# Three late q/k units, three banks and half a LayerNorm: the first stage of a Mamba, FFN and attention kernel on one core

## Chip, cores and metric

One core of a Trainium2 chip. The metric is the device time of one execution in microseconds; lower is better. A value "before" is the median of several runs.

## What is computed

The input `x` has 16 sequences of 1024 tokens with 256 features, float32. Four residual branches follow one another, each on a LayerNorm of the current `x`:

```
x = x + mamba(layernorm(x))
x = x + ffn(layernorm(x))
x = x + attention(layernorm(x))
x = x + ffn(layernorm(x))
```

- `mamba`: `xz = x @ W_in` gives 512 channels `xc` and 512 gates `z`; `xc` goes through a causal convolution with 4 taps and a SiLU and becomes `u`; `u @ W_x` gives 16 + 16 state columns, from which `dt = clip(softplus(.. @ W_dt + b_dt))` and `Bp = .. @ W_Bp`; the recurrence `h = h * (1 - dt) + u * Bp` runs over the tokens; the output is `(h + D_param * u) * silu(z) @ W_out`.
- `ffn`: each block of 32 features is scaled and rounded to a 6-bit floating grid, then one 256 x 256 product and a bias.
- `attention`: causal, 16 heads of 16 features; `q`, `k` and `v` come from `x @ W_attn + b_attn`.

## The kernel before, in words

The kernel has two stages, one after the other. The first, with the code from L402 to L993, computes the Mamba branch, the first FFN and the q, k, v projections of every sequence, and stores q and k (split into three bfloat16 parts `hi`, `mid`, `lo`), v and the residual `x_mid` to DRAM. The second does the attention and the last FFN.

**Order.** The order on each engine is written out by hand: every engine has a function `body(s, ...)`, called once for each step s. Counting semaphores join the engines; `at(name, s, k)` is the count of `name` once k of its events of sequence s are through. Step s works on several sequences at a time: the front of sequence s (`in_proj`, convolution, state projections, scan), the back of s-1 (`out_proj`, LayerNorm 1, quantisation, `ffn1`, LayerNorm 2, q, k, v), the last q/k units of s-2 (`late`), and LayerNorm 0 of s+1 (`ahead`). Steps 0, 1 and 16 lack a part of this; steps 2 to 15 have all.

**Units.** Transposed activations are 128 features x 1024 tokens per chunk; a matmul writes 512 tokens, one PSUM bank. `in_proj` (L482) has 16 units: units 0 to 7 are `xc` (4 channel blocks x 2 halves), 8 to 15 are `z`. `qk` (L556) has 8 units: unit u is half u % 2 of part n = u // 2, with n one of q and k chunks. `project` (L454, matmul line L457) issues four matmul records per unit. `tile_pair` (L475) does two tiles of 128 tokens, for `out_proj` (L497), `ffn1` (L514) and `values`. `turn` (L465) transposes.

**PSUM banks before.** `X_BANK = (2, 0, 1)` for in_proj (unit u uses u % 3), `Y_BANK = (3, 4)` for `tile_pair`, `Z_BANK = (5, 6)` for the transposes, `S_BANK = 7` and `DT_BANK = (0, 1)`, `BP_BANK = (7, 2)` for the states, `QK_BANK = (0, 1, 2, 7, 0, 1, 7, 2)` for q/k. A bank is reused when its reader has counted: in_proj 0, 1 and 2 wait for the third, fifth and sixth `qk_rest` of sequence s-2 (L486), in_proj u from 3 on for `in_proj_read` u-3.

**TensorE's body (L589).** in_proj 0 to 3; the late q/k units 6 and 7, each ahead of out_proj 0 and 1; out_proj 2 and 3; in_proj 4 to 11; two halves of turn1, in_proj, ffn1, in_proj; state_in; turn0; state_out mixed with turn2; q/k units 0 to 3 mixed with values; q/k units 4 and 5.

**ScalarE's body (L726).** It empties in_proj's banks (`in_proj_read`, L662: for `xc` units two activations, L670 into `u_sb` and L677 into `xc_pad`), applies LayerNorms 0 and 1 (`apply`, L651), copies transposes out (`feature_major`, L658), SiLU (L682), state copy (L686), exp, log and decay of dt (L691, L696, L701), `qk_hi` (L710), `qk_mid` (L715) and v (L722). The step ends with `qk_hi(5)` and `qk_mid(2)`; the next one begins with `in_proj_read` 0 to 3.

**VectorE's body (L930).** conv of channel block 0 (L863, three taps); then for each out_proj unit: add into the residual (L871), a late `qk_rest` (L918) for u < 2, one tap of conv 1, LayerNorm statistics (L832); the small chain (L191 to L213, 17 small instructions) that turns statistics into scale and bias; `qk_lo(3)` (L924); quantisation of half 0 (L227 to L241), conv 2, quantisation of half 1, conv 3; the FFN adds (L878), LayerNorm 2 with its application (L840); `early` (L887, L891); statistics of the sequence ahead; and the tail (here without its tests of `front` and `back`):

```
for c in range(NC):
    scan(s, c)
    qk_rest(s - 1, (0, 1, 2, 4)[c])
    if c == 3: qk_rest(s - 1, 5)
    skip(s, c); gate(s, c)
    if c == 2: qk_rest(s - 1, 3); qk_lo(s - 1, 0)
qk_lo(s - 1, 1); qk_lo(s - 1, 2)
```

`qk_rest` takes what `hi` left out of the PSUM bank, and so frees it; `qk_mid(n)` on ScalarE waits for both `qk_rest` of part n, `qk_lo(n)` on VectorE waits for `qk_mid(n)`. out_proj 0 waits for the fourth gate.

**SyncE's body (L423).** The DMA queue: `parts(s-2, 3)` (three stores of 256 KB, each behind `qk_hi`, `qk_mid`, `qk_lo`), the store of `x_mid`, the load of x, the load ahead, `parts(s-1, 0 to 2)`, the store of v.

## Time and profile before

| | us |
|---|---|
| median of 3 runs | 4292.22 (4290.56 to 4296.9) |
| the profiled execution | 4291.48 |
| its span, first to last instruction | 4289.7 |
| TensorE / VectorE / ScalarE busy | 3790.2 / 3155.0 / 2454.7 |
| mean granted TensorE clock | 0.963 of full speed |

The span is 1.8 us shorter than the time of its execution. In the rows, PE is TensorE's matmuls, DVE is VectorE, ACT is ScalarE. A line of a timeline gives the start in us, the duration in us, engine, source line, operation, output and inputs, shape, and xN for N instructions merged into one line; in brackets stands how long the engine was idle before and what released it. The durations of neighbouring instructions overlap a little, so distances are read from start to start.

### The profile page before, as it was taken

Reading aid. Unit: us, or ns where it says so; the run is one execution under the profiler, and the core shown is the slowest. Engines: PE = TensorE matmul, PEld = TensorE weight load, DVE = VectorE, ACT = ScalarE, POOL = GpSimd, SP = SyncE. Lnnn points to the kernel's source line nnn. Section 1 sums busy time; section 2 is a strip of 40 time slices with the busy share of each in tenths; the row PEclk is TensorE's granted clock in tenths of the full one; section 3 lists DMA queues with packets and bytes.
Section 4 is the critical chain, followed back from the end, with each engine's and each line's share of the span. In section 5 each row is a group of like instructions: output and inputs, shape, how many; then the busy total and the mean of one; then the engine's idle time right before and its main releaser. Section 6 shows DMA issues by size and latency. Waiting matters only on the chain.

```text
span 4289.7 us, 69679 instructions
## 1 busy us (share of the span) xinstructions
PE 3790.2 (88%) x21960; PEld 1893.5 (44%) x21960; DVE 3155.0 (74%) x4793; ACT 2454.7 (57%) x4354; POOL 330.6 (8%) x523
## 2 busy tenths in 40 slices
PE   5888888888888884999999999999999999999995
PEld 2455554555555453333444444444444444444443
DVE  5887888888888876777776776776677677677653
ACT  4555566656666552466565665565565565566562
POOL 0000000000000000111111111111111111111110
PEclk8899999999999997899999999999999999999997
DMA  2122121122122125333333342343343233333301
GB/s 71 42 90 72 69 74 69 69 76 90 70 72 72 67 83 102 63 66 55 56 68 59 56 76 52 55 76 65 51 66 76 42 65 76 53 59 70 65 2 39
DMA packets 160055, 278.64 MB, mean 65 GB/s; under 512 B 26912, under 2 KB 77280, under 8 KB 151584
## 3 DMA queue, kind: packets, MB, share of 16 engines
q1 hardware_dynamic: 159776, 275.02, 28.1%
q8 instruction: 163, 2.67, 0.3%
q14 instruction: 116, 0.95, 0.1%
HBM read 172.18 MB, written 101.71 MB: 64 GB/s over the span
## 4 chain that ended last, share of the span: by engine, by line
PE 38%; DVE 10%; issue 9%; ACT 4%; DVEq 0%; ACTq 0%; DMA 0%; POOL 0%; SPq 0%; POOLq 0%
PE ps L1139 12%; PE ps L1100 8%; PE ps L1122 7%; DVE m_part L1391 4%; PE ps L1162 3%; PE ps L1178 3%; ACT prob L1296 2%; PE ps L1104 2%; PE ps L1148 1%; PE ps L1155 1%; DVE y_norm L1419 1%; ACT heads_sb L1304 1%; PE ps L1169 1%; PE ps L173 1%; DVE rec L1417 1%
## 5 line engine op out<-in xcount | busy, mean ns | idle before, releaser
L1296 ACT ACTIVATE prob<-ps 128x512 f32<-128x512 f32 (+1 forms) x2432 | 1335.0, 577 | 1031.5 <-PE ps L1122 1012.9
L1391 DVE TENSOR_REDUCE m_part<-ps 128x2 f32<-128x1024 f32 (+3 forms) x1280 | 1409.3, 1113 | 657.6 <-PE ps L1104 362.1
L1100 PE MATMUL ps<-k_stack,q_stack 96*128 96x512 bf16 (+3 forms) x3072 | 810.9, 334 | 86.0 <-DVE ps L1483 43.8
L1122 PE MATMUL ps<-q_stack,k_stack 128*128 128x512 bf16 (+3 forms) x3072 | 833.7, 329 | 41.6 <-ACT prob L1296 14.8
L1139 PE MATMUL ps<-prob,v_sb 128*17 128x512 f32 (+3 forms) x6144 | 649.4, 495 | 10.3 <-ACT heads_sb L1304 4.4
L1371 POOL TENSOR_SCALAR_AFFINE_SELECT prob<-prob 128x512 f32<-128x512 f32 x512 | 323.7, 637 | 3866.3 <-ACT prob L1296 3866.3
L457 PE MATMUL ps<-xt,w_in_sb 128*128 128x512 f32 x1024 | 497.7, 633 | 116.9 <-DVE rest L918 85.5
L1100 PEld LDWEIGHTS ps<-k_stack,q_stack 96*128 96x128 bf16 x3072 | 286.3, 99 | 590.4 <-issue 234.1
L1122 PEld LDWEIGHTS ps<-q_stack,k_stack 128*128 128x128 bf16 x3072 | 273.5, 97 | 391.0 <-ACT prob L1296 228.8
L1104 PE MATMUL ps<-mask_qk,ident_h 128*128 128x128 bf16 x2048 | 399.1, 223 | 0.0
L457 PEld LDWEIGHTS ps<-xt,w_in_sb 128*128 128x128 f32 x1024 | 198.4, 202 | 366.5 <-issue 240.6
L863 DVE SCALAR_TENSOR_TENSOR u_sb<-xc_pad,conv_sb,u_sb 128x1024 f32<-128x1024 f32 x192 | 245.9, 1282 | 4.0 <-ACT xc_pad L677 0.5
L457 PE MATMUL ps<-xt,w_attn_sb 128*128 128x512 f32 x512 | 240.2, 597 | 4.4 <-DVE rest L918 4.4
L475 PE MATMUL ps<-w_out_sb,ub_sb 128*128 128x256 f32 x1024 | 230.3, 384 | 11.3 <-DVE ub_sb L908 11.3
L475 PEld LDWEIGHTS ps<-w_out_sb,ub_sb 128*128 128x128 f32 x1024 | 197.2, 193 | 54.4 <-DVE ub_sb L908 14.5
L1104 PEld LDWEIGHTS ps<-mask_qk,ident_h 128*128 128x128 bf16 x2048 | 204.7, 100 | 37.5 <-issue 1.1
L670 ACT ACTIVATE u_sb<-ps,conv_sb 128x512 f32<-128x512 f32 x128 | 87.7, 685 | 233.4 <-PE ps L457 233.4
L1139 PEld LDWEIGHTS ps<-prob,v_sb 128*17 128x17 f32 x6144 | 102.9, 95 | 205.9 <-issue 127.9
L896 DVE TENSOR_TENSOR_SCAN ub_sb<-dt_sb,ub_sb 128x1024 f32<-128x1024 f32 x64 | 146.3, 2286 | 17.9 <-ACT dt_sb L701 17.9
L1162 PE MATMUL ps<-w_proj_sb,y_t 128*128 128x256 f32 x512 | 142.1, 401 | 7.3 <-ACT y_t L1309 7.3
L1178 PE MATMUL ps<-w_ffn_t,xt_c 128*128 128x256 f32 x512 | 134.1, 391 | 12.0 <-DVE x_b L1427 12.0
L475 PE MATMUL ps<-w_ffn_t,xt 128*128 128x256 f32 x512 | 130.0, 385 | 16.5 <-ACT xt L658 16.5
(138 smaller groups left out, 4143.4 us busy)
## 6 DMA issues: line engine op xcount, KB each, us to landing
parts_dram<-part SPq DMA_DIRECT2D x192, 256.0 KB, 2.0
q_stack<-parts_dram SPq DMA_DIRECT2D x384, 128.0 KB, 4.1
k_stack<-parts_dram SPq DMA_DIRECT2D x384, 128.0 KB, 6.6
v_dram<-v_aug SPq DMA_DIRECT2D x16, 1088.0 KB, 4.6
v_sb<-v_dram SPq DMA_DIRECT2D x16, 1088.0 KB, 5.4
x_ahead<-in_L_attn_a_x SPq DMA_DIRECT2D x16, 1024.0 KB, 5.2
x_res<-in_L_attn_a_x SPq DMA_DIRECT2D x16, 1024.0 KB, 7.4
mid_dram<-x_mid SPq DMA_DIRECT2D x16, 1024.0 KB, 5.0
```

What stands on the lines that cost most here:

```text
L457: last = nc.tensor.matmul(ps[:, bank, :], weight[:, k, :], act[:, k, half * BANK:(half + 1) * BANK], start=k == 0, stop=k == KC - 1)
L475: last = nc.tensor.matmul(cols, lhs[:, k, t * P:(t + 1) * P], weight[:, k, :], start=k == 0, stop=bias is None and k == chunks - 1)
L863: nc.vector.scalar_tensor_tensor(u_sb[:, c, :], xc_pad[:, c, j:j + T], conv_sb[:, c, j:j + 1], u_sb[:, c, :], ALU.mult, ALU.add).then_inc( ...
L1100: last = nc.tensor.matmul(out_cols, q_stack[0:STACK, h, qt * P:(qt + 1) * P], k_stack[0:STACK, h, seg * BANK:seg * BANK + w], start=True, ...
L1104: last = nc.tensor.matmul(out_cols[:, w - P:w], ident_h[:], mask_qk[:], start=False, stop=True)
L1122: last = nc.tensor.matmul(ps[:, E_BANK[x % 2], m * w:(m + 1) * w], k_stack[:, h, kb * P:(kb + 1) * P], q_stack[:, h, q0:q0 + w], start=Tru ...
L1139: last = nc.tensor.matmul(ps[32 * j:32 * j + HS + 1, W_BANK, q0:BANK], v_sb[:, par, kb, g * GH + j, :], prob[:, y % PROBS, j, 0:SET_W[i]], ...
L1162: nc.tensor.matmul(ps[:, O_BANK, 0:D], y_t[:, k, :], w_proj_sb[:, k, :], start=k == 0, stop=False)
L1178: nc.tensor.matmul(cols, xt_c[:, k, t * P:(t + 1) * P], w_ffn_t[:, k, :], start=k == 0, stop=False)
L1296: nc.scalar.activation(prob[:, y % PROBS, j * PACK[i]:(j + 1) * PACK[i], 0:w], ps[:, E_BANK[x % 2], 0:PACK[i] * w].rearrange("p (h q) -> p ...
L1371: nc.gpsimd.affine_select(out=prob[:, y % PROBS, :, 0:P], in_=prob[:, y % PROBS, :, 0:P], compare_op=ALU.is_ge, fill=0.0, base=0, pattern= ...
L1391: nc.vector.tensor_reduce(m_part[:, seg, j:j + heads, qt], src, axis=AX.X, op=ALU.max, negate=True).then_inc(sem["max_read"], 1)
```

## The change

In the first stage:

- in_proj's banks are (0, 1, 2) in place of (2, 0, 1); q/k's are (0, 1, 5, 6, 7, 5, 6, 7), where 5 and 6 are the transposes' banks. in_proj 0 and 1 wait for the first and second `qk_rest` of s-2 and for the last `dt_exp`, in_proj 2 for `ub_ready`.
- Three q/k units (5, 6, 7) are late, ahead of out_proj 0, 1 and 2, where units 6 and 7 were. TensorE does in_proj 0 to 4 ahead of them, not 0 to 3; ScalarE reads 0 to 4 first. `turn1` 0 and 1 wait for `qk_rest` of units 5 and 6 of the sequence before theirs.
- ScalarE's step ends with `qk_mid(1)`; `qk_hi(5)` and `qk_mid(2)` go to the next step. VectorE's `qk_rest` 3 and `qk_lo` 0 go from the scan loop's c = 2 to behind the loop; `qk_rest` 4 and `qk_lo` 1 follow them; `qk_lo(2)` goes behind the next small chain, ahead of `qk_lo(3)`.
- The first four tiles of LayerNorm 1 are applied by VectorE (`apply1`, ahead of the quantisation of half 0), tiles 4 to 7 by ScalarE as before, with a semaphore for each half. SyncE stores part 2 at the beginning of the next step but one, ahead of part 3.

```diff
-X_BANK = (2, 0, 1)
+X_BANK = (0, 1, 2)
-QK_BANK = (0, 1, 2, 7, 0, 1, 7, 2)
+QK_BANK = (0, 1, 5, 6, 7, 5, 6, 7)
+QK_LATE = (5, 6, 7)
...
@@ body of SyncE @@
                         if late:
+                            parts(s - 2, 2)
                             parts(s - 2, 3)
...
-                            for n in range(3):
+                            for n in range(2):
                                 parts(s - 1, n)
...
@@ in_proj of TensorE @@
-                            pe.wait_ge(sem["qk_rest"], at("qk_rest", s - 2, (3, 5, 6)[u]))
-                            name = ("ub_ready", "dt_exp", "dt_exp")[u]
-                            pe.wait_ge(sem[name], at(name, s, 0))
+                            if u < 2:
+                                pe.wait_ge(sem["qk_rest"], at("qk_rest", s - 2, u + 1))
+                                pe.wait_ge(sem["dt_exp"], at("dt_exp", s, 0))
+                            else:
+                                pe.wait_ge(sem["ub_ready"], at("ub_ready", s, 0))
                         else:
                             pe.wait_ge(sem["in_proj_read"], at("in_proj_read", s, u - 2))
-                        if u == 6:
-                            pe.wait_ge(sem["qk_rest"], at("qk_rest", s - 2, 8))
...
@@ state_out of TensorE @@
-                            pe.wait_ge(sem["in_proj_read"], at("in_proj_read", s, (14, 16)[v]))
+                            pe.wait_ge(sem["in_proj_read"], at("in_proj_read", s, (16, 15)[v]))
...
@@ body of TensorE @@
                         if front:
-                            for u in range(4):
+                            for u in range(5):
                                 in_proj(s, u)
                         for u in range(NU):
-                            if late and u < 2:
-                                qk(s - 2, 6 + u, front)
+                            if late and u < len(QK_LATE):
+                                qk(s - 2, QK_LATE[u], front)
                             if back:
                                 out_proj(s - 1, u)
                         if front:
-                            for u in range(4, 12):
+                            for u in range(5, 12):
                                 in_proj(s, u)
...
                             qk(s - 1, 4, front)
-                            qk(s - 1, 5, front)
...
@@ body of ScalarE @@
                         if front:
-                            in_proj_read(s, range(4))
+                            in_proj_read(s, range(5))
                         if late:
+                            qk_hi(s - 2, 5)
                             qk_hi(s - 2, 6)
+                            qk_mid(s - 2, 2)
                             qk_hi(s - 2, 7)
-                        if front:
-                            in_proj_read(s, (4,))
-                        if late:
                             qk_mid(s - 2, 3)
                         if front:
-                            in_proj_read(s, (5, 6))
-                        if back:
-                            apply(1, s - 1, range(4))
-                        if front:
-                            in_proj_read(s, (7,))
-                            silu_u(s, 0)
+                            in_proj_read(s, (5, 6, 7))
                         if back:
                             apply(1, s - 1, (4, 5))
+                        if front:
+                            silu_u(s, 0)
...
                             qk_hi(s - 1, 4)
                             qk_mid(s - 1, 1)
-                            qk_hi(s - 1, 5)
-                            qk_mid(s - 1, 2)
...
+                    def apply1(s, some):
+                        dve.wait_ge(sem["small1"], at("small1", s + 2, SMALL))
+                        dve.wait_ge(sem["turned2"], at("turned2", s - 1, NU))
+                        for t in some:
+                            nc.vector.tensor_scalar(xn[:, t, :], x_res[:, t, :], small1[:, 1, t:t + 1],
+                                                    small1[:, 0, t:t + 1], ALU.mult, ALU.add).then_inc(sem["applied1"], 1)
...
@@ body of VectorE @@
-                            if late and u < 2:
-                                qk_rest(s - 2, 6 + u)
+                            if late and u < len(QK_LATE):
+                                qk_rest(s - 2, QK_LATE[u])
...
                         if late:
+                            qk_lo(s - 2, 2)
                             qk_lo(s - 2, 3)
                         if back:
-                            quantise(dve, s - 1, "quant1", "applied1", xn, x_q, qs, 0)
+                            apply1(s - 1, range(TPH))
+                            quantise(dve, s - 1, "quant1", "applied1", TPH, xn, x_q, qs, 0)
...
                             if front:
                                 scan(s, c)
-                            if back:
-                                qk_rest(s - 1, (0, 1, 2, 4)[c])
-                            if back and c == 3:
-                                qk_rest(s - 1, 5)
+                            if back and c < 3:
+                                qk_rest(s - 1, c)
                             if front:
                                 skip(s, c)
                                 gate(s, c)
-                            if back and c == 2:
-                                qk_rest(s - 1, 3)
-                                qk_lo(s - 1, 0)
                         if back:
+                            qk_rest(s - 1, 3)
+                            qk_lo(s - 1, 0)
+                            qk_rest(s - 1, 4)
                             qk_lo(s - 1, 1)
-                            qk_lo(s - 1, 2)
```

## Rows read from the trace of the kernel before

**Rows 1.** The page: busy time and share of the span by engine.

```profile
PE 3790.2 (88%) x21960; PEld 1893.5 (44%) x21960; DVE 3155.0 (74%) x4793; ACT 2454.7 (57%) x4354; POOL 330.6 (8%) x523
```

**Rows 2.** Timeline of TensorE: one whole step, ahead of it and behind it other steps.

```profile
210.20 8.43 PE L457 MATMUL ps<-xt,w_in_sb 128*128 128x512 f32 x12 [5.03 <-DVE rest L918]
...
1004.40 7.11 PE L457 MATMUL ps<-xt,w_in_sb 128*128 128x512 f32 x12 [5.03 <-DVE rest L918]
...
1028.60 12.18 PE L457 MATMUL ps<-xt,w_in_sb 128*128 128x512 f32 x28
...
1042.18 1.98 PE L457 MATMUL ps<-xt,w_in_sb 128*128 128x512 f32 x4 [1.40 <-ACT z_sb L677]
...
1047.85 1.13 PE L475 MATMUL ps<-w_ffn_t,xt 128*128 128x256 f32 x4 [1.09 <-ACT xt L658]
...
1096.27 1.98 PE L457 MATMUL ps<-xt,w_in_sb 128*128 128x512 f32 x4 [1.43 <-DVE rest L918]
1103.28 7.33 PE L457 MATMUL ps<-xt,w_in_sb 128*128 128x512 f32 x12 [5.03 <-DVE rest L918]
...
1499.29 7.08 PE L457 MATMUL ps<-xt,w_in_sb 128*128 128x512 f32 x12 [4.98 <-issue]
```

**Rows 3.** Timeline of VectorE: the same step, up to the next restart.

```profile
1028.80 0.69 DVE L871 TENSOR_TENSOR x_res<-x_res,ps 128x512 f32<-128x512 f32 x1 [0.91 <-PE ps L475]
...
1033.55 1.23 DVE L924 TENSOR_TENSOR part<-rest,part 128x1024 bf16<-128x1024 f32 x1
1037.27 1.22 DVE L227 TENSOR_REDUCE qs<-xn 128x32 f32<-128x1024 f32 x1 [2.49 <-ACT xn L651]
...
1041.73 3.92 DVE L863 SCALAR_TENSOR_TENSOR u_sb<-xc_pad,conv_sb,u_sb 128x1024 f32<-128x1024 f32 x3
...
1064.97 2.67 DVE L840 TENSOR_SCALAR xn<-x_mid,small 128x256 f32<-128x256 f32 x8
...
1098.51 0.74 DVE L918 SCALAR_TENSOR_TENSOR rest<-ps,b_qk,part 128x512 f32<-128x512 f32 x1
1099.17 1.22 DVE L924 TENSOR_TENSOR part<-rest,part 128x1024 bf16<-128x1024 f32 x1
1100.30 2.28 DVE L896 TENSOR_TENSOR_SCAN ub_sb<-dt_sb,ub_sb 128x1024 f32<-128x1024 f32 x1
```

**Rows 4.** Timeline of ScalarE: the same step.

```profile
1005.04 1.06 ACT L715 ACTIVATE part<-rest 128x1024 bf16<-128x1024 f32 x1 [3.00 <-DVE rest L918]
1006.00 0.67 ACT L670 ACTIVATE u_sb<-ps,conv_sb 128x512 f32<-128x512 f32 x1
1006.57 0.59 ACT L677 ACTIVATE xc_pad<-ps 128x512 f32<-128x512 f32 x1
...
1035.16 2.07 ACT L651 ACTIVATE xn<-x_res,small 128x256 f32<-128x256 f32 x4
...
1045.69 1.06 ACT L682 ACTIVATE u_sb<-u_sb 128x1024 f32<-128x1024 f32 x1 [0.67 <-DVE u_sb L863]
...
1099.29 1.06 ACT L715 ACTIVATE part<-rest 128x1024 bf16<-128x1024 f32 x1 [3.01 <-DVE rest L918]
```

**Rows 5.** Timeline of VectorE: end of the first step, start of the next.

```profile
114.43 2.29 DVE L896 TENSOR_TENSOR_SCAN ub_sb<-dt_sb,ub_sb 128x1024 f32<-128x1024 f32 x1
116.75 1.28 DVE L901 SCALAR_TENSOR_TENSOR ub_sb<-u_sb,d_sb,ub_sb 128x1024 f32<-128x1024 f32 x1
118.07 1.23 DVE L908 TENSOR_TENSOR ub_sb<-ub_sb,z_sb 128x1024 f32<-128x1024 f32 x1
...
144.13 1.22 DVE L227 TENSOR_REDUCE qs<-xn 128x32 f32<-128x1024 f32 x1 [3.43 <-ACT xn L651]
```

**Rows 6.** Timelines of TensorE in step 1 and of VectorE in step 16.

```profile
119.35 16.42 PE L475 MATMUL ps<-w_out_sb,ub_sb 128*128 128x256 f32 x64 [7.81 <-DVE ub_sb L908]
...
1620.81 1.22 DVE L924 TENSOR_TENSOR part<-rest,part 128x1024 bf16<-128x1024 f32 x1
1623.04 1.22 DVE L227 TENSOR_REDUCE qs<-xn 128x32 f32<-128x1024 f32 x1 [1.01 <-ACT xn L651]
```

More of the change, by code:

```diff
@@ L214, in small_chain, with quantise @@
             assert k[0] == SMALL
-        def quantise(dve, s, name, applied, xn, x_q, qs, half, parts=range(4)):
+        def quantise(dve, s, name, applied, n_applied, xn, x_q, qs, half, parts=range(4)):
             tiles = slice(half * TPH, (half + 1) * TPH)
@@ L225, in quantise @@
             if 0 in parts:
-                dve.wait_ge(sem[applied], at(applied, s, (half + 1) * TPH))
+                dve.wait_ge(sem[applied], at(applied, s, n_applied))
                 nc.vector.tensor_reduce(sc, v, axis=AX.X, op=ALU.max, apply_absolute_value=True).then_inc(sem[name], 1)
@@ L446, in _ @@
                     body(n_seq, front=False, ahead=False)
+                    parts(n_seq - 1, 2)
                     parts(n_seq - 1, 3)
@@ L510, in turn1 @@
                         else:
-                            pe.wait_ge(sem["feature_major2"], at("feature_major2", s - 1, u + 3))
+                            pe.wait_ge(sem["qk_rest"], at("qk_rest", s - 1, u + 6))
                         turn(u, xn).then_inc(sem["turned1"], 1)
@@ L523, in state_in @@
                         pe.wait_ge(sem["u_ready"], at("u_ready", s, NC))
-                        pe.wait_ge(sem["ub_ready"], at("ub_ready", s, 0))
+                        pe.wait_ge(sem["qk_rest"], at("qk_rest", s - 1, 0))
                         for c in range(NC):
@@ L558, in qk @@
                         n, half = divmod(u, 2)
-                        pe.wait_ge(sem["feature_major2"], at("feature_major2", s, 2 * half + 2))
-                        if u >= 4:
-                            pe.wait_ge(sem["qk_rest"], at("qk_rest", s, (1, 2, 4, 3)[u - 4]))
-                            if u == 7 and front:
-                                pe.wait_ge(sem["in_proj_read"], at("in_proj_read", s + 2, 4))
+                        pe.wait_ge(sem["feature_major2"], at("feature_major2", s, (2, 4, 3, 4, 2, 4, 2, 4)[u]))
+                        if u in QK_LATE:
+                            pe.wait_ge(sem["qk_rest"], at("qk_rest", s, u - 2))
                         else:
                             pe.wait_ge(sem["qk_rest"], at("qk_rest", s, 0))
-                            if front:
-                                name = ("dt_exp", "dt_exp", "ub_ready", "ub_ready")[u]
-                                pe.wait_ge(sem[name], at(name, s + 1, (7, 8, 8, 7)[u]))
+                            if front and u < 2:
+                                pe.wait_ge(sem["dt_exp"], at("dt_exp", s + 1, u + 7))
+                            if front and u == 4:
+                                pe.wait_ge(sem["ub_ready"], at("ub_ready", s + 1, 7))
                         col = (n % 2) * D + (n // 2) * P
@@ L640, in _ @@
                     body(n_seq, front=False, ahead=False)
-                    qk(n_seq - 1, 6, False)
-                    qk(n_seq - 1, 7, False)
+                    for u in QK_LATE:
+                        qk(n_seq - 1, u, False)
                 @block.scalar
@@ L651, in apply @@
                             nc.scalar.activation(dst[:, t, :], src[:, t, :], ACT.Identity, bias=small1[:, 0, c:c + 1],
-                                                 scale=small1[:, 1, c:c + 1]).then_inc(sem[f"applied{r}"], 1)
+                                                 scale=small1[:, 1, c:c + 1]).then_inc(sem[("applied0", "applied1_late")[r]], 1)
                     def feature_major(r, s, some):
@@ L822, in _ @@
                     body(n_seq, front=False, ahead=False)
+                    qk_hi(n_seq - 1, 5)
                     qk_hi(n_seq - 1, 6)
+                    qk_mid(n_seq - 1, 2)
                     qk_hi(n_seq - 1, 7)
@@ L990, in _ @@
                     body(n_seq, front=False, ahead=False, ahead2=False)
-                    qk_rest(n_seq - 1, 6)
-                    qk_rest(n_seq - 1, 7)
+                    for u in QK_LATE:
+                        qk_rest(n_seq - 1, u)
+                    qk_lo(n_seq - 1, 2)
                     qk_lo(n_seq - 1, 3)
@@ L1438, in quant3 @@
                     def quant3(s, half, parts):
-                        quantise(dve, s, "quant3", "applied3", xn_c, xq_c, qs_c, half, parts)
+                        quantise(dve, s, "quant3", "applied3", (half + 1) * TPH, xn_c, xq_c, qs_c, half, parts)
                     def add3(s, par, u, bank=O_BANK):
```

5 lines of the change are left out of this document (2 added, 3 removed).

## The prediction

> **What bounds the kernel now.** I read the page first: TensorE is busy for 88% of the span and VectorE for 74% [rows 1], so no engine is full, and what counts is who waits for whom. The change lies in the first stage; the second gets the same code and the same data, and I cost it at nothing. From step 2 on, the first stage repeats a body. Its clearest mark is a wait of TensorE: after the first unit of a step's input projection it stands 5.03 us for VectorE's `rest` (L918), then runs on with units 1, 2 and 3. I call this the restart. There are 14 of them, from 210.20 to 1499.29, one every 1289.09/13 = 99.2 us; the step read below goes from 1004.40 to 1103.28 [rows 2].
>
> The timelines of the three engines show one closed loop, with hardly any slack. From the restart TensorE runs without a gap through three in_proj units, two q/k units and four out_proj units until 1028.60, that is 24.20 us. VectorE takes the last out_proj result at 1028.80, runs the statistics and the small chain until 1033.55, then one `lo` (L924), then waits 2.49 us for ScalarE's LayerNorm, and starts the quantisation (L227) at 1037.27. After it comes conv 2 at 1041.73; ScalarE's SiLU at 1045.69 waited 0.67 us for exactly that, and TensorE's ffn1 at 1047.85 waited 1.09 us for the copy behind the SiLU [rows 2 to 4]. From there the way leads through ffn1, the state projections and the decays to VectorE's tail: scan, `rest`, skip and gate for each channel block. In the tail, `rest` of unit 3 starts at 1098.51, and the restart comes 4.77 us later, when `rest` of unit 4 is through [rows 2, 3]. A time change counts where it moves one of these links.
>
> **The restart, which decides.** Before, units 1 and 2 of in_proj wait for banks that q/k units 4 and 5 filled. Afterwards in_proj 0, 1 and 2 go to banks 0, 1, 2, whose last readers (`rest` 0 and 1, behind scans 0 and 1, and the `early` products) are done by then, and q/k unit 5 leaves TensorE's tail. So q/k ends one unit earlier than 1094.84 (1096.27 less the wait of 1.43 [rows 2]); a unit of four matmuls costs (12.18 - 0.16)/7 = 1.72 us, so it ends at 1093.1, and three in_proj units are through by 1098.3. But bank 0 comes round again with in_proj 3, which waits for ScalarE's read of unit 0. Ahead of that read ScalarE's queue has `qk_mid(1)`, which waits for `qk_rest` of unit 3, and VectorE now issues this only after the scan, skip and gate of block 3. `lo` 0 is put behind it too. The time from the old start of `rest` 3, which scan 3 now takes:
> - scan 2.32, skip 1.32, gate 1.15 (1.23 less the usual overlap of 0.08), as in the first step, where no `rest` stands between them: 4.79 [rows 5];
> - `rest` 3 to the start of `qk_mid`: 0.78 [rows 3, 4];
> - `qk_mid` to the read behind it: 0.96; the two activations of read 0: 0.57 + 0.59; wake-up 0.04: together 2.12 [rows 4].
>
> That is 7.7 us (4.79 + 0.78 + 2.12 = 7.69) in place of 4.77: **the restart comes 2.9 us later**. What follows it has the same length as before: five units (in_proj 3 and 4, q/k 5, 6 and 7, where it was in_proj 1 to 3 and q/k 6 and 7) and four out_proj. The third late q/k unit is hidden in no gap, but another in_proj unit has gone ahead to pay for it. out_proj 0's own wait (gate 3, at 4.8) is no longer last. The later reads find their units done: read 1 ends 1.2 us after read 0, while TensorE is still at unit 3. So all 2.9 us reach the small chain.
>
> **Between small chain and quantisation.** Before: 3.72 us from `lo` to quantisation (1033.55 to 1037.27). Afterwards two `lo` of 1.13 (1099.17 to 1100.30) and four tiles of LayerNorm on VectorE, at 2.67/8 = 0.33 each as in the second LayerNorm: 2.26 + 1.34 + about 0.05 for the semaphore = 3.65 us [rows 3]. The wait for ScalarE is gone, and the work that takes its place is as long. I count 0. ScalarE is rid of 2.07 us there [rows 4], and TensorE has one in_proj unit less before turn1 and should lose its wait of 1.40 at 1042.18 [rows 2]; both end ahead of the quantisation, so neither shortens the loop. The second half of the LayerNorm stays on ScalarE and is due only after conv 2. If ScalarE were late there, conv 2's 3.9 us are the cover; without it the quantisation of half 1 would wait.
>
> **SyncE's queue.** The store of q/k part 2 moves past the stores of `x_mid` and loads of x: three stores of 256 KB, each waiting for `hi`, `mid`, `lo` 2. `lo` 2 and 3 are out 2.3 us after the small chain, some 25 us before LayerNorm 2 is applied (1064.97 [rows 3]), which directly follows the residual1 that the next entry needs. If they were late, the load of x behind them would be too; it has until the next step's first add. Part 2's buffer is next written at the end of the step. 0 on the path. The bank choices for state_out wait for reads 15 and 16 in place of 14 and 16; the state copy behind read 16 is later than either: 0.
>
> **The clock.** After the wait TensorE runs at the lower of its two levels (1.2 GHz, granted 0.5) for a while: the three units of the restart take 7.08 to 8.43 us where 3 x 1.72 + 0.16 = 5.32 would do, a loss of 1.8 to 3.1, mean 2.0 [rows 2]. The new wait is longer, 1098.3 to 1106.2 = 7.9 us. The nearest row is step 1's out_proj after 7.81 us of idleness: 16.42 us for four units [rows 6]. An out_proj unit at full clock costs (24.20 - 6.95 - 2 x 1.72)/4 = 3.45 [rows 2], four 14.0, so the loss is 2.4. Bounds: loss 0 (-2.0 a step) and 3.1 (+1.1). As the rows of both kinds overlap, I take half of the difference between 2.4 and 2.0: **+0.2 a step**.
> The Trainium skill (TensorE: Matmul & The Clock Gate, section on HAM oscillation) says that a burst which follows each idle wait starts cold, every time, and prices it at half of the throttled time; that speaks against a change that leaves one long wait per step, and by that rule the sum is the forecast's, and the lower bound of 0 is out. The trace agrees: all 14 restarts lose.
>
> **First and last step.** In body 1 the restart term does not arise (no q/k in the tail before it, and out_proj waits for the gate, 7.81 us [rows 6]), and no `lo` stands after the small chain: VectorE waited 3.43 us for ScalarE and now works 1.37 instead: -2.1 [rows 5]. In the last body there is no in_proj: the gate comes 3.0 earlier (`rest` 3 and `lo` 0, 1.79, and `rest` 4 and 5, 0.74 each less overlaps [rows 3], leave), the third late unit adds 1.7, and 3.6 us in place of 2.2 (1623.04 less 1620.81) lie before the quantisation [rows 6]: about +0.1.
>
> **Sum:** 14 x (2.9 + 0.2) = 43.4; less 2.1, plus 0.1: 41.4 us. The profiled execution took 4291.48 us, so 4332.9; the median of the runs is 4292.22, 0.7 above it. **4333 us**, 1.0% slower. About 0.2% (9 us) is what a measurement can tell from no change.
>
> **Rivals.**
> - *TensorE runs through (faster).* If read 0 were not held, in_proj 3 and 4 and q/k 5 would follow at once, and out_proj would start at gate 3, 4.8 after the anchor; its end with q/k 6 and 7 is 4 x 3.45 + 2 x 1.72 = 17.2 later, at 22.0 against 4.77 + 24.20 = 29.0 now. -7.0 a step, x14 = -98: 4191 us with the -2 of the first step. It decides once `qk_mid(1)` ends before out_proj 0 may start, that is once `rest` 3 is done by 3.0 after the anchor instead of 5.5. The Trainium skill (Perfetto Trace Analysis, Identifying the Most-Contended Engine) would have one close the gaps of the busiest engine first, which argues for this case. For it speaks that the 5.03 and 1.43 us waits vanish by name; against it the program order on ScalarE, which waited 3.01 us at 1099.29 for the same `rest` 3 already [rows 4]. Chance 6%.
> - *No change: the loop went through TensorE's own order.* If ffn1 were set by TensorE's queue and not by the quantisation, one in_proj unit less (1.72) and the lost wait (1.40) would pay the 2.9 back: -0.2 + 0.2, in all 4290 us. Against it: the releasers at 1045.69 and 1047.85 [rows 2, 4]. Chance 6%. That the change does not do what it says, with banks refilled only where they were, has the same result and is in these 6%.
> - *The clock no longer falls.* Forecast less 14 x 2.2: 4302 us, still slower. Chance 6%.
> - *The clock stays low longer, and a second wait opens (ScalarE's applications late for half 1).* 14 x 1 more: 4347. Chance 10%.
> - Forecast as above, with half a microsecond a step of error either way (7 us) and the clock's usual scatter: 72%.
>
> **Numbers.** The range must leave out the two cases at 6% and little more: from 4300 to 4350. Slower by over 0.2% holds the forecast and both clock cases: 0.87 of their 0.88, as the third case lies so near the bound. Same 0.06, faster 0.07.
>
> **What would show it.** In the profile afterwards: TensorE's wait for `rest` gone from L457, in its place about 8 us of waiting for ScalarE's `xc_pad` once a step; restarts 102.3 us apart (99.2 + 3.1); ScalarE waiting for `rest` some 8 us ahead of `qk_mid(1)` where it waited 3; no wait of the quantisation for ScalarE. I am wrong if steps are 99 us or less apart, if in_proj 3 follows in_proj 2 at once, or if the time from the last out_proj to the quantisation is not 8.4 us.

## The result, and the profile after

The changed kernel takes 4340.29 us (median of 4 runs, 4336.3 to 4348.24), the kernel before 4291.67 on the same chip: ratio 1.0113 [1.0096, 1.0131]. The profiled executions took 4342.73 and 4291.48 us. By the medians that is 48.6 us more, by the profiled pair 51.2; the prediction had 41.4. Line numbers are those of each kernel's own code: the matmul of `project` is L457 in the kernel before and L460 in the kernel after.

The page first. TensorE's instructions are as many as in [rows 1], VectorE has 64 more and ScalarE 64 fewer: 16 steps of four LayerNorm tiles. No engine has become full.

```profile
PE 3798.8 (88%) x21960; PEld 1899.4 (44%) x21960; DVE 3177.5 (73%) x4857; ACT 2422.4 (56%) x4290; POOL 329.1 (8%) x523
```

The timeline of TensorE, of the kernel after, one step, with the first and the last restart around it:

```profile
211.07 6.18 PE L460 MATMUL ps<-xt,w_in_sb 128*128 128x512 f32 x8 [7.90 <-ACT xc_pad L678]
...
1017.37 5.31 PE L460 MATMUL ps<-xt,w_in_sb 128*128 128x512 f32 x12
1030.64 6.00 PE L460 MATMUL ps<-xt,w_in_sb 128*128 128x512 f32 x8 [7.96 <-ACT xc_pad L678]
...
1055.44 12.39 PE L460 MATMUL ps<-xt,w_in_sb 128*128 128x512 f32 x28
...
1074.66 1.13 PE L478 MATMUL ps<-w_ffn_t,xt 128*128 128x256 f32 x4 [3.09 <-ACT xt L659]
...
1133.04 6.00 PE L460 MATMUL ps<-xt,w_in_sb 128*128 128x512 f32 x8 [7.96 <-ACT xc_pad L678]
...
1542.69 5.97 PE L460 MATMUL ps<-xt,w_in_sb 128*128 128x512 f32 x8 [7.96 <-ACT xc_pad L678]
```

Compare with [rows 2]. The waits of 5.03 and 1.43 us for `rest` are gone. Three in_proj units run through (1017.37, x12, 5.31 us), then TensorE stands 7.96 us for the `xc_pad` of read 0, and two units follow (x8). There are again 14 restarts, from 211.07 to 1542.69, one every 1331.62/13 = 102.43 us.

The timeline of VectorE, of the kernel after, from scan 3 of one step to the quantisation in the next body:

```profile
1022.90 2.28 DVE L900 TENSOR_TENSOR_SCAN ub_sb<-dt_sb,ub_sb 128x1024 f32<-128x1024 f32 x1
1025.22 1.28 DVE L905 SCALAR_TENSOR_TENSOR ub_sb<-u_sb,d_sb,ub_sb 128x1024 f32<-128x1024 f32 x1
1026.55 1.23 DVE L912 TENSOR_TENSOR ub_sb<-ub_sb,z_sb 128x1024 f32<-128x1024 f32 x1
1027.69 0.74 DVE L922 SCALAR_TENSOR_TENSOR rest<-ps,b_qk,part 128x512 f32<-128x512 f32 x1
...
1055.64 0.69 DVE L875 TENSOR_TENSOR x_res<-x_res,ps 128x512 f32<-128x512 f32 x1 [0.25 <-PE ps L478]
...
1060.38 2.36 DVE L928 TENSOR_TENSOR part<-rest,part 128x1024 bf16<-128x1024 f32 x2
1062.66 1.38 DVE L849 TENSOR_SCALAR xn<-x_res,small 128x256 f32<-128x256 f32 x4
1064.08 1.22 DVE L228 TENSOR_REDUCE qs<-xn 128x32 f32<-128x1024 f32 x1
```

Skip and gate of block 3 now stand between scan 3 (1022.90) and `rest` 3 (1027.69). Later, where [rows 3] had one `lo` and a wait for ScalarE, two `lo` (1060.38, 2.36) and four LayerNorm tiles (1062.66, 1.38) lie ahead of the quantisation at 1064.08, with no wait among them.

The timeline of ScalarE, of the kernel after, beside it:

```profile
1028.47 1.06 ACT L716 ACTIVATE part<-rest 128x1024 bf16<-128x1024 f32 x1 [7.79 <-DVE rest L922]
1029.43 0.67 ACT L671 ACTIVATE u_sb<-ps,conv_sb 128x512 f32<-128x512 f32 x1
1030.00 0.59 ACT L678 ACTIVATE xc_pad<-ps 128x512 f32<-128x512 f32 x1
...
1072.50 1.06 ACT L683 ACTIVATE u_sb<-u_sb 128x1024 f32<-128x1024 f32 x1 [3.82 <-DVE u_sb L867]
```

Here is why the restart comes later, in three rows: `qk_mid(1)` (1028.47) waited 7.79 us for `rest` 3, and read 0 (1029.43 and 1030.00), which has had its data since in_proj 0 ended, stands behind it in ScalarE's queue. TensorE's restart at 1030.64 is the end of that read.

Where the 51.3 us of the two spans lie, by the start of the second stage (the memset of `q_stack` on VectorE, 1680.88 before and 1723.80 after):

```
part                                    before     after      measured  predicted
to the first restart                     210.20     211.07       +0.9      +0.8 (2.9 - 2.1)
13 steps                                1289.09    1331.62      +42.5     +40.3 (13 x 3.1)
last restart to the end of stage 1       181.59     181.11       -0.5      +0.3 (0.2 + 0.1)
first stage                             1680.88    1723.80      +42.9     +41.4
second stage                            2608.82    2617.20       +8.4      0
```

The second stage is the same code in all kernels here; its length is the span less the start of that memset. In the profiled executions of the changed kernel and of the twelve experiments below it took 2604.0 to 2617.4 us, and the one execution of the kernel before, 2608.8, lies within that. So 8.4 us is within that scatter, and not a cost that the profiles show to belong to the change.

### The profile page after: what moved, and what is told of

Same layout as the page of the kernel before. It is cut to its first block, busy times and chain, and to the rows that moved or that the text cites. A ratio compares the mean times of both kernels' runs of the same rounds, so it can differ in the third digit from the quotient of the medians.

```text
span 4341.0 us, 69691 instructions
## 1 busy us (share of the span) xinstructions
PE 3798.8 (88%) x21960; PEld 1899.4 (44%) x21960; DVE 3177.5 (73%) x4857; ACT 2422.4 (56%) x4290; POOL 329.1 (8%) x523
## 4 chain that ended last, share of the span: by engine, by line
PE 37%; DVE 10%; issue 9%; ACT 4%; DVEq 0%; ACTq 0%; DMA 0%; POOL 0%; SPq 0%; POOLq 0%
PE ps L1143 11%; PE ps L1104 8%; PE ps L1126 6%; DVE m_part L1395 4%; PE ps L1166 3%; PE ps L1182 3%; ACT prob L1300 2%; PE ps L1108 2%; PE ps L1152 1%; PE ps L1159 1%; DVE y_norm L1423 1%; ACT heads_sb L1308 1%; PE ps L1173 1%; PE ps L174 1%; DVE rec L1421 1%
## 5 line engine op out<-in xcount | busy, mean ns | idle before, releaser
L460 PE MATMUL ps<-xt,w_in_sb 128*128 128x512 f32 x1024 | 501.6, 638 | 117.1 <-ACT xc_pad L678 115.5
L460 PEld LDWEIGHTS ps<-xt,w_in_sb 128*128 128x128 f32 x1024 | 202.7, 206 | 364.6 <-issue 219.4
L460 PE MATMUL ps<-xt,w_attn_sb 128*128 128x512 f32 x512 | 242.8, 598 | 3.0 <-DVE rest L922 3.0
L716 ACT ACTIVATE part<-rest 128x1024 bf16<-128x1024 f32 x64 | 67.5, 1054 | 198.4 <-DVE rest L922 198.4
L875 DVE TENSOR_TENSOR x_res<-x_res,ps 128x512 f32<-128x512 f32 x64 | 44.0, 687 | 160.5 <-PE ps L478 160.5
L711 ACT ACTIVATE part<-ps,b_qk 128x512 bf16<-128x512 f32 x128 | 87.1, 681 | 133.0 <-PE ps L460 132.8
```

What stands on the lines that cost most here:

```text
L460: last = nc.tensor.matmul(ps[:, bank, :], weight[:, k, :], act[:, k, half * BANK:(half + 1) * BANK], start=k == 0, stop=k == KC - 1)
```

## The experiments

The theory: the wait is read 0 behind `qk_mid(1)` behind `rest` 3 behind gate 3, with the small chain to quantisation unchanged and the clock a little worse. The rivals: the step is set elsewhere (by TensorE's own order or by ScalarE's applications), or most of the loss is the clock. The first four kernels below are compared with 4288.95 us for the kernel before. Lengths of a step are means over steps 2 to 14, from scan 3 to scan 3; before 99.16, after 102.43. The anchor is the start of what VectorE does behind gate 2 (`rest` 3 before, scan 3 after), and the link is the stretch from the last add of out_proj to the quantisation of half 0.

**Only the place of `rest` 3 undone.**

```diff
+                            if back and c == 2:
+                                qk_rest(s - 1, 3)
+                                qk_lo(s - 1, 0)
                         if back:
-                            qk_rest(s - 1, 3)
-                            qk_lo(s - 1, 0)
                             qk_rest(s - 1, 4)
```

> The changed kernel with one part undone: VectorE issues rest 3 and lo 0 behind gate 2 again, ahead of scan 3. My theory (the restart waits for qk_mid(1), that for rest 3): the restart comes 4.8 us sooner after the start of what follows gate 2 (2.9 us in place of 7.7), the wait of TensorE before in_proj 3 shrinks from 7.96 to about 3.1 us, and the clock loses between 0 and the 2.4 us of now. Steps of 95.2 to 97.6 us in place of 102.4; 14 x 4.8 to 7.2 = 67 to 101 us less than the changed kernel, 4240 to 4273, so faster than the kernel before. Rival (the loop runs through TensorE's own order, the wait before in_proj 3 is paid back later): steps stay within 1 us of 102.4, about 4335.

Measured: 4285.1 us, 0.9989 [0.998, 0.9999]; a step takes 98.28. Timeline of TensorE of this kernel:

```profile
996.19 5.40 PE L460 MATMUL ps<-xt,w_in_sb 128*128 128x512 f32 x8 [3.17 <-ACT xc_pad L678]
```

And that of VectorE:

```profile
993.25 0.74 DVE L922 SCALAR_TENSOR_TENSOR rest<-ps,b_qk,part 128x512 f32<-128x512 f32 x1
```

From `rest` 3 to the restart 2.94 us (993.25 to 996.19), where the changed kernel has 7.74 from the same anchor. The place of these two instructions costs 102.43 - 98.28 = 4.15 us a step, more than the whole change. What is left of the change saves 0.9 us a step against the kernel before, less than the 1.6 to 4.0 that I had expected. Two stretches at the lower clock account for it: the restarts still lose 1.7 to 3.1 us (units 3 and 4 take 5.31 to 6.74 us where 3.60 would do), though the wait is only 3.17, and in 7 of the 13 steps the units behind the 3.09 us wait ahead of ffn1 are slow too, for about 1.7 us (once 2.8), which they never are in the changed kernel.

**Only the LayerNorm's first half back on ScalarE.**

```diff
                         if front:
-                            in_proj_read(s, (5, 6, 7))
+                            in_proj_read(s, (5, 6))
+                        if back:
+                            apply(1, s - 1, range(4))
+                        if front:
+                            in_proj_read(s, (7,))
...
-                            apply1(s - 1, range(TPH))
```

> The changed kernel with LayerNorm 1's first half back on ScalarE, behind reads 5 and 6 as before. My theory: between small chain and quantisation VectorE then has two lo (2.26 us) and ScalarE beside it four activations (2.07) that start as read 6 ends, at about the end of the small chain; quantisation starts 2.3 us after the chain in place of 3.7, so a step is 1.4 us shorter (101.0), 4320 us: the move to VectorE, which I counted at 0, costs 1.4 a step in this kernel. Rival (ScalarE is then late for SiLU and reads, which is why the work was moved): steps of 102.4 or more, and the wait of 1 to 1.4 us of TensorE for z_sb comes back.

Measured: 4309.88 us, 1.0046 [1.003, 1.0063]; a step takes 100.79 (some 100.1, some 101.3). Timeline of VectorE:

```profile
1045.51 0.69 DVE L872 TENSOR_TENSOR x_res<-x_res,ps 128x512 f32<-128x512 f32 x1 [0.25 <-PE ps L478]
...
1052.52 1.21 DVE L228 TENSOR_REDUCE qs<-xn 128x32 f32<-128x1024 f32 x1
```

Last add to quantisation is 7.01 us against 8.44 after: ScalarE applies while VectorE makes the two `lo`, so on VectorE the same work costs 1.43 us a step, all on the path. The first stage is 20.9 us shorter than the changed kernel's, as expected; TensorE's wait for `z_sb` is back (1.60 us), as the rival said, and costs the step nothing that shows. The other 10.9 of the 31.8 us between the profiled executions lie in the second stage, within its scatter.

**The kernel before, with only that half moved to VectorE.**

```diff
+                            apply1(s - 1, range(TPH))
                             quantise(dve, s - 1, "quant1", "applied1", TPH, xn, x_q, qs, 0)
```

> The kernel before with only this one part of the change: four tiles of LayerNorm 1 by VectorE. There one lo stands before it, and VectorE waits 2.49 us for ScalarE. My theory: 1.13 + 1.38 = 2.5 us in place of 3.72, 1.2 us less a step: 98.0 in place of 99.2, 14 x 1.2 + 2.1 = 19 us less, 4273. Rival (TensorE's queue sets ffn1): the wait for z_sb (1.40) is gone as well and steps change by 0 or by 1.4 to 1.7, and the start of ffn1 is released by TensorE's own order.

Measured: 4290.48 us, 1.0006 [0.9997, 1.0016]: no gain, where 19 us less were expected. ScalarE's order here is that of the changed kernel: tiles 4 and 5 stand ahead of the first SiLU. The link did shrink, by 1.17 us (`lo` to quantisation 2.55 against 3.72). The timeline of VectorE of this kernel:

```profile
1029.73 1.23 DVE L928 TENSOR_TENSOR part<-rest,part 128x1024 bf16<-128x1024 f32 x1
1030.87 1.38 DVE L849 TENSOR_SCALAR xn<-x_res,small 128x256 f32<-128x256 f32 x4
1032.28 1.22 DVE L227 TENSOR_REDUCE qs<-xn 128x32 f32<-128x1024 f32 x1
```

And that of TensorE, the first restart and a late one:

```profile
208.89 7.67 PE L457 MATMUL ps<-xt,w_in_sb 128*128 128x512 f32 x12 [5.03 <-DVE rest L922]
...
999.30 8.40 PE L457 MATMUL ps<-xt,w_in_sb 128*128 128x512 f32 x12 [5.03 <-DVE rest L922]
```

The gain went into the restart: its three units took 7.67 us at the first restart, 8.05, 8.22 and 8.32 at the next ones and 8.39 to 8.41 from the seventh on (8.34 at the last), where the kernel before has 7.08 to 7.34 from the fifth on. The steps grow with it, from 98.2 to 99.0, the length they had before the edit. The windows, of this kernel and then of the kernel before, of the stretches from restart to last add and from there to ffn1 (for each engine its busy time and its number of instructions; PEclk is the granted clock):

```profile
core 0: us, PE busy (x) PEld busy (x) DVE busy (x) ACT busy (x) POOL busy (x), PEclk, DMA share, GB/s
999.30:1024.99 25.69, 25.69 (x85) 17.34 (x86) 18.01 (x22) 7.02 (x11) 0.00 (x0) 0.88 0.25 97
1024.99:1042.86 17.87, 16.50 (x45) 7.21 (x43) 16.85 (x39) 14.38 (x23) 0.00 (x0) 1.00 0.08 29
...
```

```profile
1004.40:1028.80 24.40, 24.40 (x85) 16.83 (x86) 18.01 (x22) 7.03 (x11) 0.00 (x0) 0.93 0.26 102
1028.80:1047.85 19.05, 16.56 (x45) 7.21 (x43) 15.57 (x35) 16.24 (x27) 0.00 (x0) 1.00 0.07 28
...
```

The stretch with the link (the second) is 1.18 us shorter, 17.87 for 19.05; the one with the restart is 1.29 longer, 25.69 for 24.40, at a granted clock of 0.88 for 0.93.

**The wait filled** with repeats of an in_proj unit (its result is written over by the unit that counts):

```diff
+                        if u == 2:
+                            for _ in range(4):
+                                project(X_BANK[2], w_in_sb[:, :, P:2 * P], xt0, 0)
```

> The changed kernel with four extra projections in the place where TensorE waits: in_proj 2 is computed four times more into the same bank ahead of its count (same numbers, work that the reference doesn't need), 4 x 1.72 = 6.9 of the 7.96 us wait. The restart itself stays where it is. My theory: in_proj 3 and 4 then run at the full clock, 3.6 us in place of 6.0; a step loses 2.4 us: 100.0, 14 x 2.4 = 34 us less than the changed kernel, 4306. Rival A (the clock does not depend on the wait): steps 102.4. Rival B (TensorE's time at the restart is not on the loop): in_proj 3 and 4 are faster and steps are still 102.4.

Measured: 4330.14 us, 1.0096 [1.0079, 1.0112]. Timeline of TensorE:

```profile
1014.14 12.18 PE L460 MATMUL ps<-xt,w_in_sb 128*128 128x512 f32 x28
1027.41 3.70 PE L460 MATMUL ps<-xt,w_in_sb 128*128 128x512 f32 x8 [1.10 <-ACT xc_pad L681]
...
1069.12 1.26 PE L478 MATMUL ps<-w_ffn_t,xt 128*128 128x256 f32 x4 [3.09 <-ACT xt L662]
...
1070.39 1.91 PE L478 MATMUL ps<-w_ffn_t,xt 128*128 128x256 f32 x4
...
1082.04 1.03 PE L478 MATMUL ps<-w_ffn_t,xt 128*128 128x256 f32 x4
```

A step takes 101.13 in the mean, where 100.0 was expected, and the kernel saves 10 us against the changed one, where 34 were expected. The restart stays where ScalarE puts it, and its two units take 3.70 us instead of 6.00, in all 14 restarts (granted clock 1.00 from 1027.41 to 1031.10). In 5 of the 13 steps that is all, and they take about 100.1. In the others the next wait, 3.09 us ahead of ffn1, is now followed by slow units (the one at 1070.39 took 1.91 where a like one takes 1.03), and they take about 101.8. So the changed kernel pays 2.3 us a step for the clock, and when one place is cured another opens.

**`lo` 2 and 3 off the link** (from here on against 4290.45 us):

```diff
-                        if late:
-                            qk_lo(s - 2, 2)
-                            qk_lo(s - 2, 3)
...
                             conv(s, 2)
+                        if late:
+                            qk_lo(s - 2, 2)
...
+                                if late and u == 1:
+                                    qk_lo(s - 2, 3)
```

> The changed kernel with one part taken off the link: lo 2 goes behind conv 2, lo 3 behind the second FFN add, so that only the four tiles of LayerNorm stand between small chain and quantisation. Theory A (a step is the sum of the loop's links, the clock's loss stays at 2.4): 3.7 us become 1.4, steps 102.4 - 2.3 = 100.1, 4308. Theory B (the clock's loss is not a constant of the kernel; it takes up part of any saving, as in the run with LayerNorm alone on VectorE, where the link shrank and the units after the wait went from 7.1 to 8.4 us): steps uneven or above 100.1, with in_proj 3 and 4 at other lengths than 6.0. Rival (lo was hidden): 102.4.

Measured: 4336.23 us, 1.0108 [1.0091, 1.0125], no change from the changed kernel. That is the number of the rival, by which `lo` was hidden; the windows decide against it. The windows of the same two stretches and of the one from ffn1 to the turning of `x_ahead`, of the changed kernel and of this one:

```profile
1030.64:1055.64 25.00, 25.00 (x85) 17.17 (x86) 14.39 (x20) 8.49 (x13) 0.00 (x0) 0.91 0.27 106
1055.64:1074.66 19.02, 14.99 (x41) 6.37 (x39) 18.00 (x40) 12.37 (x20) 0.00 (x0) 1.00 0.15 55
1074.66:1092.28 17.62, 17.62 (x77) 10.30 (x77) 14.63 (x36) 8.46 (x16) 0.00 (x0) 1.00 0.20 61
...
```

```profile
1032.92:1058.31 25.39, 25.39 (x85) 17.26 (x86) 14.38 (x19) 8.49 (x13) 0.00 (x0) 0.89 0.27 105
1058.31:1075.25 16.94, 14.78 (x40) 6.45 (x39) 15.89 (x35) 12.37 (x20) 0.00 (x0) 1.00 0.00 1
1075.25:1094.56 19.31, 19.31 (x77) 11.37 (x77) 16.79 (x41) 8.46 (x16) 0.00 (x0) 0.91 0.33 109
...
```

Again the link gave 2.08 us (16.94 for 19.02) and the clock took them: 0.39 in the restart's stretch and 1.69 from ffn1 on (19.31 for 17.62, at 0.91 for 1.00). The step settles at 102.40 in both, to the hundredth (means 102.43 and 102.39).

**Both undone**, `rest` 3 by the first diff and `lo` by the one above:

> Rest 3 and lo 0 back in the loop, and lo 2 and 3 off the link. Theory A: 102.4 - 4.8 - 2.3 = 95.3 us a step, 4241. Theory B: the run with rest 3 alone had 98.2 where 97.6 was due, with a second stretch at the lower clock behind the 3.09 us wait for ffn1 in some steps; again 0.5 to 2 us above the sum, 96 to 97.5, 4250 to 4270. Below the kernel before in both (99.2, 4289).

Measured: 4260.0 us, 0.9936 [0.9919, 0.9952]; 96.82 a step (94.6 to 98.0), 1.46 less than with `rest` 3 alone. The link is 2.07 us shorter; but behind the wait ahead of ffn1, now 2.17 us, units are slow in 11 of the 13 steps, where it was 7.

**This, with one extra in_proj unit in the 3.17 us wait**, the filling edit with a count of one:

```diff
+                            for _ in range(1):
+                                project(X_BANK[2], w_in_sb[:, :, P:2 * P], xt0, 0)
```

> The kernel of e6 with one extra projection (in_proj 2 twice, work that the reference doesn't need) in the 3.2 us wait ahead of in_proj 3, which leaves 1.4 us. Against e6, theory: in_proj 3 and 4 at full clock, 3.6 in place of 5.4 to 6.7, 1.8 to 3 us a step less, as long as the wait ahead of ffn1 (3.09) does not bring the clock down instead: 93.5 to 95.5, 4220 to 4245. If only the clock behind ffn1 takes it up, as in two of three steps of e4, the saving is 0.7 to 1.3. Rival (TensorE's clock is not on the loop here since VectorE's tail or conv 0 sets the first add): no change against e6.

Measured: 4223.23 us, 0.9847 [0.9831, 0.9864], 94.28 a step, 2.5 less for 1.7 us of work done for nothing; in_proj 3 and 4 take 3.70 in every step. In 8 of the 13 steps units behind the wait ahead of ffn1 are still slow.

**The same, and no extra unit, with ScalarE's first copy for ffn1 ahead of its SiLU:**

```diff
-                            silu_u(s, 2)
-                            in_proj_read(s, (11,))
                         if back:
                             feature_major(1, s - 1, (0, 1))
                         if front:
+                            silu_u(s, 2)
+                            in_proj_read(s, (11,))
```

> The kernel of e6 with ScalarE's copies of turn1 (halves 0 and 1) ahead of the third SiLU, which waits for conv 2. Theory (the path from quantisation to ffn1 goes over conv 2 and that SiLU): ffn1 comes 3 us sooner after the quantisation, VectorE's conv 3 (1.5 us) takes over as the next wait, at ffn1's third unit. 1.5 to 3 us a step less than e6: 93 to 95.5, 4210 to 4245, and the second stretch at the lower clock is gone. Rival (TensorE's queue or VectorE's second quantisation sets the time of state_in anyway): within 0.5 us of e6.

Measured: 4216.43 us, 0.9826 [0.981, 0.9842], 94.21 a step. Timeline of TensorE, two restarts that follow each other:

```profile
953.18 5.31 PE L460 MATMUL ps<-xt,w_in_sb 128*128 128x512 f32 x12
961.67 3.70 PE L460 MATMUL ps<-xt,w_in_sb 128*128 128x512 f32 x8 [3.17 <-ACT xc_pad L678]
...
1009.29 1.10 PE L478 MATMUL ps<-w_ffn_t,xt 128*128 128x256 f32 x4 [1.72 <-DVE x_mid L883]
...
1046.17 5.31 PE L460 MATMUL ps<-xt,w_in_sb 128*128 128x512 f32 x12
1054.67 5.40 PE L460 MATMUL ps<-xt,w_in_sb 128*128 128x512 f32 x8 [3.18 <-ACT xc_pad L678]
```

The wait is the same, 3.17 and 3.18 us, after the same work, and once 3.70 us follow, once 5.40; most steps take 93.0 and 94.7 in turn. So a step's clock loss isn't fixed by its own wait alone. The Trainium skill (TensorE: Matmul & The Clock Gate, HAM oscillation) describes a loop with a wait for data of some 3 to 5 us in each pass, where every burst starts at the lower clock. The trace agrees in all 14 restarts of the changed kernel, behind 7.9 us of waiting, and in all 14 of the run with `rest` 3 alone moved back, behind 3.17. Here, behind 3.17 us as well, it held in 8 of 14; where the two differ, the measurement decides for this kernel.

**With the extra unit on top** (from here on against 4290.23 us):

> e8 with one extra projection (in_proj 2 twice) in the 3.2 us wait ahead of in_proj 3. Theory: e8's steps (92.99 to 95.8, mean 94) lose the slower clock of in_proj 3 and 4, 1.8 us, and no other wait above 2 us is left: 92 to 92.5, 4190. Rival: the clock falls elsewhere, 94.

Measured: 4208.79 us, 0.9811 [0.9796, 0.9826]; every step from 92.98 to 93.01. That is the length of the fast steps of the run above and no less: the 92 to 92.5 us a step and 4190 us expected were too low.

**`lo` alone off the link, with the long wait filled (four units)**, both diffs as above on the changed kernel. This tells whether the 2.1 us were lost to the clock:

> e5 (lo off the link, no gain: steps of 102.4) with the 7.96 us wait filled by four extra projections as in e4. Theory B (e5's saving of 2.3 us went to the clock, at the restart 0.4 and in a second stretch at the lower clock behind ffn1): with the restart at full clock the saving shows: 102.4 - 2.3 - 2.4 = 97.7, up to 99.4 where the second stretch stays; 4255 to 4280, 50 to 75 us less than e4's 4330. Rival (the saved work was not on the path): the same as e4, 4330.

Measured: 4294.69 us, 1.001 [1.0001, 1.002]; steps of 98.03 and 99.72, mean 98.94, against 101.13 with the filled wait alone. The 2.19 us are back. Expected were 97.7 to 99.4 a step, which held, and 4255 to 4280 us, which did not, and did not follow from those steps: 13 times 3.0 to 4.7 less than 102.43 is 4279 to 4301.

**The reads put first.** The changed kernel with `rest` 3 left where the change put it, and only ScalarE's order changed:

```diff
                         if front:
-                            in_proj_read(s, range(5))
+                            in_proj_read(s, range(3))
+                        if late:
+                            qk_mid(s - 2, 1)
+                        if front:
+                            in_proj_read(s, (3, 4))
...
                             qk_hi(s - 1, 4)
-                            qk_mid(s - 1, 1)
...
```

> The changed kernel with one edit: ScalarE reads in_proj 0, 1 and 2 ahead of qk_mid(1); VectorE's order stays as changed, with rest 3 behind the gates. My theory (the wait for qk_mid(1) is what holds TensorE): the wait of 7.96 us before in_proj 3 vanishes, out_proj 0 waits for gate 3 or VectorE's conv 0 for the tail; the last add comes about 21.9 us after scan 3 begins in place of 32.7, so steps of 91.6 us, 14 x 10.8 = 151 less than the changed kernel, 4185; this is the case of the prediction in which TensorE runs through. The clock has no long wait left at the restart. Rival (rest 3 behind the gates is itself the cost, whoever waits for it): steps stay above 99.

Measured: 4195.92 us, 0.9787 [0.977, 0.9804]; most steps 92.2, some 93.8, mean 92.71, where 91.6 and 4185 us were expected. Timeline of TensorE:

```profile
1031.90 8.75 PE L460 MATMUL ps<-xt,w_in_sb 128*128 128x512 f32 x20
...
1042.43 3.72 PE L478 MATMUL ps<-w_out_sb,ub_sb 128*128 128x256 f32 x16
...
1079.00 1.13 PE L478 MATMUL ps<-w_ffn_t,xt 128*128 128x256 f32 x4 [3.09 <-ACT xt L659]
```

Of ScalarE:

```profile
1035.10 0.69 ACT L671 ACTIVATE u_sb<-ps,conv_sb 128x512 f32<-128x512 f32 x1
1035.67 0.60 ACT L678 ACTIVATE xc_pad<-ps 128x512 f32<-128x512 f32 x1
...
1043.00 1.06 ACT L716 ACTIVATE part<-rest 128x1024 bf16<-128x1024 f32 x1 [4.32 <-DVE rest L926]
```

And of VectorE:

```profile
1037.44 2.28 DVE L904 TENSOR_TENSOR_SCAN ub_sb<-dt_sb,ub_sb 128x1024 f32<-128x1024 f32 x1
...
1041.08 1.22 DVE L916 TENSOR_TENSOR ub_sb<-ub_sb,z_sb 128x1024 f32<-128x1024 f32 x1
...
1059.98 0.69 DVE L879 TENSOR_TENSOR x_res<-x_res,ps 128x512 f32<-128x512 f32 x1 [0.25 <-PE ps L478]
```

Read 0 runs at 1035.10, and `qk_mid(1)` waits at 1043.00 with nothing urgent behind it. All five in_proj units run in one piece (x20, 8.75 us), and out_proj starts 0.13 us after gate 3 ends (1042.43, 1041.08 + 1.22). The wait of 3.09 us ahead of ffn1 is still there, and in the four steps of 93.7 to 93.9 the units behind it are slow. From scan 3 to the last add 22.54 us: this is the prediction's rival "TensorE runs through", which had 22.0 and 4191 us. It needed no earlier `rest` 3, only three reads that don't stand behind it.

**All that paid, together** (reads first, `lo` off the link, copy early, by the diffs above; `rest` 3 where the change has it, nothing done twice):

> e10 with lo 2 and 3 off the link and ScalarE's copies ahead of the third SiLU. Theory A: 2.3 and 1.5 to 3 us less than e10, down to TensorE's own work, 88.1 us busy a step in the trace of before: 89 to 91 us a step, 4130 to 4175. Rival (VectorE, 83.5 us busy a step and 1.4 more with the LayerNorm, binds through its waits): 91 to 93, about 4185, no gain over e10.

Measured: 4159.1 us (5 runs, 4155.59 to 4165.58), 0.9692 [0.9679, 0.9705]; every step from 89.85 to 89.89, and no wait ahead of ffn1 above 1.72 us. It is the fastest version here, 3.1% below the kernel before and 4.2% below the changed one.

## Why the prediction was right, and where it was off

- **The restart** (2.9 later): 7.74 us from scan 3 to restart (1022.90 to 1030.64) against 4.77, so 2.97. ScalarE's wait ahead of `qk_mid(1)` is 7.79. This is the mechanism as forecast, and most of the 3.27 us by which a step grew. Shown from both sides: with `rest` 3 moved back the restart comes at 2.94, with the reads ahead of `qk_mid(1)` it is gone and the step 9.7 us shorter.
- **Last add to quantisation** (8.4, no change): 8.44. The sum was right, but the 0 was made of two terms, and the runs price them: two `lo` in place of one and the LayerNorm on VectorE each lengthen the link, by 2.08 for the two `lo` and 1.43 for the LayerNorm, as long as the other stays; the wait for ScalarE that they replace was as long.
- **The rest of the loop** (0, with SyncE's queue and the state banks in it): from the quantisation to ffn1 10.58 us in both kernels (1037.27 to 1047.85, 1064.08 to 1074.66), from ffn1 to the next anchor 50.66 and 50.65.
- **First step** (-2.1): quantisation at 142.06 in place of 144.13, -2.07.
- **The clock** (+0.2 a step) is the term that was mis-sized. The loss settled at 6.00 - 3.60 = 2.40 us a step, against a mean of 7.36 - 5.32 = 2.04: +0.36. (By the 3.70 us that the two units take where the wait is filled, it is 2.30.) The prediction had named the row that gives 2.4 [rows 6] and taken half of the difference; the whole of it was right. That is 14 x 0.16 = 2.2 us of the miss. It also took the loss as a term that stands by itself, and the runs show that it doesn't: see below.
- **Last body** (+0.3 in the table): -0.5. Up to its quantisation the +0.1 held: 32.37 us from the anchor before, 32.45 after. The stretch from there to the end of the first stage, which the prediction left out, is 1.2 us shorter (57.84 and 56.60), for a reason that was not followed up; the last step's clock cost 0.6 in place of 0.2.
- **Second stage** (0): +8.4 in the profiled pair, +5.7 left over by the medians (48.6 - 42.9). Its scatter of 13 us between executions of the same code covers either; whether a microsecond or two of it is the change's stays open. It is most of the distance between 4333 and 4340.29. In the first stage the sum came near (42.9 for 41.4) in part by luck: a clock term too small and a last body too long offset each other.
- **The rivals.** "No change through TensorE's own order" fell: the steps are 102.4 apart. "The clock no longer falls" fell in the changed kernel and was made true at the restart by filling its wait, at 100.1 in the steps where nothing else opened. "The clock stays low longer, and a second wait opens" fell in both halves: the loss is 2.40, and VectorE's quantisation of half 1 waits for nothing. "TensorE runs through" was rightly priced (7.0 less a step than before and 4191 us in all; 6.96 in the steps of 92.2 and 4195.92 us), and rightly not expected of this change, since `qk_mid(1)` holds read 0.

## What to carry to other kernels

In these traces ScalarE did its instructions in the order of the program: read 0 had its data when in_proj 0 to 2 were through (1017.37 + 5.31) and ran at 1029.43, behind `qk_mid(1)`. So ask of each instruction that waits long who is queued behind it, and who waits for that: a read that frees a bank belongs ahead of work that is due late. Here the edit of three reads' place took 135.7 us off the first stage of the changed kernel (144 us by the medians; the banks of the change were already there), and `rest` 3 needed no move. And where TensorE's clock falls in its waits, a shortened link is no gain until the length of a step has been measured: look at the same windows in both kernels and see whether the clock took it back. Take such a wait away whole, rather than make it shorter.

## What the runs showed that I had not expected

In two pairs of kernels the clock's loss made up for a saving whole. Taking 1.17 us off the link of the kernel before left the settled step at 99.0 (98.88 and 99.10 in turn before, 98.98 afterwards), taking 2.08 off the changed kernel's left it at 102.40; the units behind the waits grew by about as much, over some steps in the first case (7.67 to 8.40 us). With the wait of 7.96 us filled, the same edit gave 2.19 us (101.13 to 98.94). The same wait of 3.17 us was followed by full clock in one step and by 1.7 us of loss in the next. What gives such a balance no run here shows; the cause stays open.

The Trainium skill (Perfetto Trace Analysis, Optimization Strategy) says of the same gap repeating on the engine that should be full that it can mean too few buffers. The 7.96 us gap repeats 14 times and looks like it, as in_proj 3 waits for bank 0; but with the same three banks, reordered reads on ScalarE remove it, so here it was an order and no lack of banks.
